# One 448-column value product for the two halves of the exponentials, its halves summed by VectorE, and step orders by phase

## The chip, the cores and the metric

The kernel runs on one core of a Trainium2 chip. The metric is the device time of one execution in microseconds (us), the median of several runs; lower is better. Engines: TensorE (PE, with its weight loads PEld), VectorE (DVE), ScalarE (ACT), GpSimd (POOL), and SyncE (SP), which issues the DMAs.

## What is computed

Two layers of cross attention over a batch of 8, 16 heads of 32 dimensions, 224 queries, 750 keys. Each layer, for each batch entry:

```python
Q, K, V = query @ Wq.T + bq, ctx @ Wk.T + bk, ctx @ Wv.T + bv   # split into 16 heads
scores = einsum('bhqd,bhkd->bhqk', Q, K) / sqrt(32)
attn = softmax(scores)
context = einsum('bhqk,bhkd->bhqd', attn, V)
x = query + context @ Wo.T + bo
out = (x - mean(x)) / sqrt(var(x) + 1e-5) * gamma + beta
```

The second layer takes the first's output as its query and the same `ctx_1024`. Everything is float32.

## The kernel before

**Precision by halves.** Products run in the type fp32r. An operand is split into a rounded part `hi` and the rest `lo = value - hi`. A projection is three passes (lines 545 to 547): hi by hi, hi by lo, lo by hi. The exponentials are split too: ScalarE writes `e_hi` (rounded, line 793) and the full value into `e_ring` (line 796), and GpSimd writes `e_lo = e_ring - e_hi` (line 998; in the last two groups VectorE takes every second one, line 919).

**Tiles and groups.** An item is one batch entry of one layer: 16 items, and a tail (item 16) that finishes the last. An item has 4 groups of 4 heads, so there are 64 groups. The program is a software pipeline in slots, one for each group: in a slot a group is projected, the one before it has its row maxima found (S, M), the one before that its exponentials (X) and value products (Y), and the one before that is normalised (N).

**Steps.** Each engine runs a list of steps for each slot, written out by hand in a table; `Item.at(g)` picks the row. Before the change there are 12 rows: 4 for the first item, 4 for all middle items, 4 for the tail. Steps that don't exist for an item are skipped.
- V0 V1 V2, K0 K1, Q: projections, in two PSUM banks `proj`. TensorE multiplies; ScalarE writes hi, VectorE lo.
- S0 to S7: raw scores, 4 heads by 2 halves of the queries. TensorE writes 2 x 376 columns into one pair of banks (lines 626, 627), VectorE takes the row maximum of 752 columns (line 865). S(n+1) waits on TensorE for the maximum of S(n). M0, M1: TensorE turns the maxima (line 636), ScalarE writes them as rows of `q_stack` (line 786).
- X0 to X11: shifted scores, 2 key tiles of 125 x 224 queries each (line 648), then `e_hi`, `e_ring`, `e_lo`.
- Y0 to Y11: value products, three for each head. Y(n) is four matmuls with 65 columns of weights (32 of V hi, 32 of V lo, a column of ones that gives the softmax's sum): for each of two key tiles `e_hi` (line 663) and `e_lo` (line 664), 224 moving columns each, all added up in `pv`. Y9 to Y11 of a group run in the next slot. Each of the two banks of `pv` holds two heads side by side.
- A0, A1: ScalarE copies one bank of `pv` (two heads, 65 x 448) to `pv_sb` (line 803).
- E0 to E2 (SP): DMAs of `pv_sb` to `pv_wide` and of its sums to `sums`, and the inverted sums back. N0 to N5 (VectorE): reciprocal, adding and scaling, then `a_hi` (line 909) and `a_lo` (line 911).
- O0, O1: output projection of the item before, 512 columns, and the residual; G, F, R, D: layer norm (lines 938 and 945 on VectorE); T: turning the output for layer 2; P: splitting weight and context pieces; W: storing the result; H, L, U: other DMAs of SP.

In an item with an output, O lies in slot 3 and G, F in slot 0 of the next item. Every wait is on a counting semaphore: `pv_done` counts Y steps, `pv_taken` counts copies out of `pv`. Each engine runs its list strictly in order.

Of the kernel before, what the change touches and what calls it, by code (L numbers as in the profile page):

```python
# [13 lines left out]
GROUP = 4  # L14
# [5 lines left out]
def table(*slots):  # L20
# [11 lines left out]

LAG = 3
PE_STEPS = table(
# [51 lines left out]
SP_STEPS = table(  # L86
# [1025 lines left out]
```

## Time and profile before

| | us |
|---|---|
| median of 3 runs (1497.86 to 1500.06) | 1499.13 |
| the profiled execution | 1497.14 |
| its span, first to last instruction | 1495.4 |
| TensorE busy | 1441.6 (96%) |
| VectorE busy | 973.5 (65%) |
| ScalarE busy | 1074.5 (72%) |
| GpSimd busy | 1053.5 (70%) |

What lies around the span is 1.7 us. Matmuls overlap in the pipeline: a matmul of 224 columns is shown as 267 ns long, though the next one starts much sooner. So a busy TensorE says only that its gaps are shorter than that overlap; its rate is read from the starts of successive matmuls.

### The profile page before, as it was taken

To read this page: it belongs to the slowest core of one execution; us is meant where nothing else is said; L and a number is where in the kernel's file an instruction comes from. 1 tells how busy PE (TensorE), PEld (TensorE's weight loads), DVE (VectorE), ACT (ScalarE), POOL (GpSimd) and SP (SyncE) were. 2 spreads that over 40 slices of the span, in tenths; PEclk is the share of its full clock that TensorE was granted. 3 is DMA by queue.
4 is the path that set the end of the run, shared out by engine and by line. 5 is a ranking of instruction groups with operands and counts; after the bars stand their busy time and mean duration, and the time that the engine had idled before them with its cause. 6 is when DMAs were issued, how large, how long until landed. Compare 5 with 4: busy or idle time off the path is not lost.

```text
span 1495.4 us, 31387 instructions
## 1 busy us (share of the span) xinstructions
PE 1441.6 (96%) x10944; PEld 1378.8 (92%) x10944; DVE 973.5 (65%) x1457; ACT 1074.5 (72%) x2354; POOL 1053.5 (70%) x936
## 2 busy tenths in 40 slices
PE   6999999999999999999999999999999999999995
PEld 5899999999999999999999999999999999999983
DVE  4466666767657576676866657666676757657564
ACT  3577777777767777777777777777777777777763
POOL 2477776768677676777767768677777767777663
PEclk9799999999999999999999999999999999999997
DMA  6557646655656646657557566556557457555532
GB/s 181 100 120 124 151 101 119 141 94 139 119 119 128 109 115 121 146 128 154 111 128 156 128 137 134 92 135 110 127 105 132 102 98 156 99 117 132 103 64 56
DMA packets 141323, 180.65 MB, mean 121 GB/s; under 512 B 43240, under 2 KB 96616, under 8 KB 141168
## 3 DMA queue, kind: packets, MB, share of 16 engines
q1 hardware_dynamic: 141168, 178.64, 57.9%
q8 instruction: 90, 1.47, 0.5%
q14 instruction: 65, 0.53, 0.2%
HBM read 56.64 MB, written 11.24 MB: 45 GB/s over the span
## 4 chain that ended last, share of the span: by engine, by line
PE 39%; DMA 4%; SPq 3%; ACT 2%; DVE 1%; issue 1%; POOL 1%; DVEq 0%; POOLq 0%; ACTq 0%
PE proj L545 7%; PE proj L547 7%; PE proj L546 7%; PE sc L648 5%; PE pv L663 5%; PE pv L664 4%; DMA q_stack<-stage_hi 3%; PE sc L626 3%; PE sc L627 2%; SPq L455 2%; SPq L457 1%; POOL e_lo L998 1%; DMA sums<-pv_sb 1%; ACT e_hi L793 1%; ACT e_ring L796 1%
## 5 line engine op out<-in xcount | busy, mean ns | idle before, releaser
L998 POOL TENSOR_TENSOR e_lo<-e_ring,e_hi 125x448 fp32r<-125x448 f32 x756 | 902.6, 1211 | 345.7 <-ACT e_ring L796 276.5
L865 DVE TENSOR_REDUCE row_max<-sc 112x1 fp32r<-112x752 f32 x512 | 479.8, 937 | 359.0 <-PE sc L627 357.3
L793 ACT ACTIVATE e_hi<-sc 125x448 fp32r<-125x448 f32 x768 | 420.9, 548 | 151.9 <-PE pv L664 92.0
L796 ACT ACTIVATE e_ring<-sc 125x448 f32<-125x448 f32 x768 | 424.3, 552 | 1.0 <-DVE e_lo L919 1.0
L663 PE MATMUL pv<-e_hi,v_sb 125*65 125x224 f32 x1536 | 352.4, 267 | 9.5 <-POOL e_lo L998 8.4
L664 PE MATMUL pv<-e_lo,v_sb 125*65 125x224 f32 x1536 | 350.3, 266 | 0.0
L648 PE MATMUL sc<-q_stack,k_stack 128*125 128x224 f32 x1536 | 281.5, 277 | 1.1 <-ACT e_ring L796 0.5
L648 PEld LDWEIGHTS sc<-q_stack,k_stack 128*125 128x125 f32 x1536 | 233.5, 188 | 7.1 <-ACT e_ring L796 4.6
L545 PE MATMUL proj<-w_hi,c_hi 128*125 128x256 f32 x768 | 222.1, 289 | 9.3 <-DVE w_lo L855 6.7
L663 PEld LDWEIGHTS pv<-e_hi,v_sb 125*65 125x65 f32 x1536 | 210.1, 137 | 16.3 <-issue 13.8
L547 PE MATMUL proj<-w_lo,c_hi 128*125 128x256 f32 x768 | 217.5, 283 | 0.0
L546 PE MATMUL proj<-w_hi,c_lo 128*125 128x256 f32 x768 | 217.5, 283 | 0.0
L664 PEld LDWEIGHTS pv<-e_lo,v_sb 125*65 125x65 f32 x1536 | 209.8, 137 | 7.8
L626 PE MATMUL sc<-k_stack,q_stack 96*112 96x376 f32 x512 | 181.0, 353 | 9.9 <-DVE row_max L865 6.5
L545 PE MATMUL proj<-c_hi,w_hi 128*128 128x376 f32 (+1 forms) x512 | 173.3, 339 | 1.4 <-DVE v_sb L874 1.4
L627 PE MATMUL sc<-k_stack,q_stack 96*112 96x376 f32 x512 | 172.6, 337 | 0.0
L547 PE MATMUL proj<-c_lo,w_hi 128*128 128x376 f32 (+1 forms) x512 | 171.4, 335 | 0.0
L546 PE MATMUL proj<-c_hi,w_lo 128*128 128x376 f32 (+1 forms) x512 | 170.8, 334 | 0.0
L779 ACT ACTIVATE stage_hi<-proj,cols 128x224 fp32r<-128x224 f32 (+2 forms) x192 | 101.4, 535 | 82.8 <-PE proj L547 43.6
L545 PEld LDWEIGHTS proj<-w_hi,c_hi 128*125 128x125 f32 x768 | 145.0, 189 | 11.6 <-DVE w_lo L855 7.0
L884 DVE SCALAR_TENSOR_TENSOR stage_lo<-proj,cols,stage_hi 128x224 fp32r<-128x224 f32 (+2 forms) x192 | 103.7, 548 | 68.8 <-ACT stage_hi L779 68.6
L546 PEld LDWEIGHTS proj<-w_hi,c_lo 128*125 128x125 f32 x768 | 145.3, 189 | 0.0
(80 smaller groups left out, 2200.7 us busy)
## 6 DMA issues: line engine op xcount, KB each, us to landing
k_stack<-stage_hi SPq DMA_DIRECT2D x256, 187.5 KB, 4.4
k_stack<-stage_lo SPq DMA_DIRECT2D x128, 187.5 KB, 4.9
raw<-in_ctx_t SPq DMA_DIRECT2D x62, 375.0 KB, 4.1
q_stack<-stage_hi SPq DMA_DIRECT2D x256, 56.0 KB, 4.3
pv_wide<-pv_sb SPq DMA_DIRECT2D x128, 112.0 KB, 2.6
raw<-in_w_pieces SPq DMA_DIRECT2D x28, 256.0 KB, 3.1
q_stack<-stage_lo SPq DMA_DIRECT2D x128, 56.0 KB, 4.1
pv_wide<-inverse SPq DMA_DIRECT2D x64, 112.0 KB, 2.5
```

The source lines that it names most:

```text
L545: nc.tensor.matmul(target, w, a, start=(k == 0), stop=False)
L546: nc.tensor.matmul(target, w2, a, start=False, stop=False)
L547: return nc.tensor.matmul(target, w, a2, start=False, stop=(k == KT - 1))
L626: nc.tensor.matmul(sc[0:QH, 0, 0:SPAN], q, k_stack[0:3 * DK, b, j, 0:SPAN], start=True, stop=True)
L627: nc.tensor.matmul(sc[0:QH, 1, 0:SPAN], q, k_stack[0:3 * DK, b, j, SKV - SPAN:SKV], start=True, stop=True).then_inc(scores_ready, 1)
L648: mm = nc.tensor.matmul(sc[0:KEYS, 2 + c % 2, n * SQ:(n + 1) * SQ], k_stack[:, b, j, ks], q_stack[:, b, j, :], start=True, stop=True)
L663: nc.tensor.matmul(target, values, e_hi[0:KEYS, c % 4, n * SQ:(n + 1) * SQ], start=(kt == 0), stop=False)
L664: mm = nc.tensor.matmul(target, values, e_lo[0:KEYS, c % 4, n * SQ:(n + 1) * SQ], start=False, stop=(kt == NKT - 1))
L793: nc.scalar.activation(e_hi[:, c % 4, :], src, ACT.Exp, scale=SCALE).then_inc(e_hi_act, 1)
L796: nc.scalar.activation(e_ring[0:KEYS, c % 3, :], src, ACT.Exp, scale=SCALE).then_inc(exp_done, 1)
L865: nc.vector.tensor_reduce(row_max[0:QH, j // 2, qt, j % 2:j % 2 + 1], sc[0:QH, 0:2, 0:SPAN], AX.XY, ALU.max).then_inc(max_done, 1)
L998: nc.gpsimd.tensor_tensor(e_lo[:, c % 4, :], e_ring[0:KEYS, c % 3, :], f32(e_hi[:, c % 4, :]), ALU.subtract).then_inc(e_lo_pool, 1)
```

## The change

`e_hi` and `e_lo` become two halves of one tile `e_both`. A value product multiplies both at once: the moving operand is 2 x 224 columns (rounded half, low half) of one key tile, so Y(n) is two matmuls of 448 columns where it was four of 224. The result of a head fills a bank: 224 columns of products with the rounded half and 224 with the low half. VectorE adds the two with a `tensor_reduce` over an axis of length 2 (stride 224 columns) out of PSUM, into `pv_sb`. So step A leaves ScalarE's lists, and VectorE's get A0 to A3, one for each head; `pv_taken` counts 4 to a group instead of 2. TensorE waits at the first product of every head for the head two before it to be taken; before, it waited at every second head for the bank of two heads. A3 of a group runs in the next slot, behind Y11.

The tables have 32 rows, 4 for each of 8 phases: item 0, item 1, items 2 to 6, 7, 8, 9, 10 to 15, and the tail. All lists are new in the order of their steps. `store_result` waits for one half of the output at a time.

```diff
+PHASES = [0, 1, 2, 2, 2, 2, 2, 3, 4, 5, 6, 6, 6, 6, 6, 6, 7]
 PE_STEPS = table(
...
-    "X0 V0 M1 X1 Y9 X2 S0 Y10 V1 Y11 X3 S1 Y0 X4 Y1 X5 S2 K0 S3 K1 M0 Y2 Y3 X6 X7 S4 Y4 Q T0 X8 Y5 Y6 X9 S5 T1 V2 S6 X10 Y7 X11 Y8 S7",
+    "M1 X0 V0 X1 Y9 S0 X2 Y10 Y11 V1 S1 X3 Y0 Y1 X4 S2 X5 K0 S3 Y2 K1 Y3 M0 X6 X7 Y4 S4 Q X8 Y5 X9 S5 V2 S6 Y6 X10 Y7 X11 S7 Y8",
...
 ACT_STEPS = table(
...
-    "X0 M1 V0 P0 X1 X2 X3 A1 V1 X4 D P1 X5 K0 M0 K1 X6 P2 X7 Q T0 A0 X8 X9 P3 T1 V2 X10 X11",
+    "M1 X0 X1 X2 V0 X3 P0 V1 D X4 K0 P1 X5 M0 X6 K1 X7 Q X8 X9 V2 X10 X11",
...
 DVE_STEPS = table(
...
-    "G0 S0 G1 S1 V0 S2 V1 P0 S3 N0 K0 F0 N2 K1 S4 P2 F1 Q S5 S6 N3 V2 S7 N4 N5 P1 P3",
+    "S0 G0 V0 A3 S1 G1 V1 S2 K0 S3 N0 P0 A0 F0 S4 K1 Q S5 A1 S6 N2 F1 S7 N3 V2 A2 N4 N5",
...
         def at(self, g):
-            return g + UNITS * (1 - self.first + self.tail)
+            return g + UNITS * PHASES[self.lo]
...
-        e_hi = sb("e_hi", [KEYS, 4, PAIR], F32R)
-        e_lo = sb("e_lo", [KEYS, 4, PAIR], F32R)
+        e_both = sb("e_both", [KEYS, 4, 2, PAIR], F32R)
+        e_hi, e_lo = e_both[:, :, 0, :], e_both[:, :, 1, :]
...
             def store_result(it, count):
-                sp.wait_ge(out_ready, count)
                 dst = out[it.i - 2 - B] if it.lo > B + 1 else x1[it.i - 2]
                 for t in range(2):
+                    sp.wait_ge(out_ready, count - 1 + t)
                     sp.dma_start(dst[t * QH:(t + 1) * QH, :], y_sb[0:QH, t, :]).then_inc(out_stored, 16)
...
-                pv_count = [(it.i * (2 * UNITS) + 2 * (g - 2)) for g in range(UNITS)]
+                pv_count = [(it.i * (GROUP * UNITS) + GROUP * (g - 2)) for g in range(UNITS)]
...
             def times_values(v, c, gv):
-                if c in (0, 2 * PER_HEAD):
-                    wait(pe, pv_taken, v * 2 - 1 + c // (2 * PER_HEAD))
+                if m == 0:
+                    wait(pe, pv_taken, v * GROUP + (j - 1))
                 hi_ready(pe, v, c)
                 lo_ready(pe, v, c)
                 for n in range(2):
                     kt = 2 * m + n
-                    target = pv[0:VCOLS, j // 2, (j % 2) * SQ:(j % 2 + 1) * SQ]
+                    target = pv[0:VCOLS, j % 2, 0:PAIR].rearrange("p (a q) -> p a q", a=2)
                     values = v_sb[:, gv // 2, kt, GROUP * (gv % 2) + j, :]
-                    nc.tensor.matmul(target, values, e_hi[0:KEYS, c % 4, n * SQ:(n + 1) * SQ], start=(kt == 0), stop=False)
-                    mm = nc.tensor.matmul(target, values, e_lo[0:KEYS, c % 4, n * SQ:(n + 1) * SQ],
-                                          start=False, stop=(kt == NKT - 1))
+                    mm = nc.tensor.matmul(target, values, e_both[0:KEYS, c % 4, :, n * SQ:(n + 1) * SQ],
+                                          start=(kt == 0), stop=(kt == NKT - 1))
                 mm.then_inc(pv_done, 1)
...
-            def take_products(v, n):
-                act.wait_ge(pv_done, v * PAIRS + 2 * PER_HEAD * (n + 1))
-                wait(act, wide_loaded, v * (16 * WIDE_DMAS))
-                wait(act, sums_spread, v * 16)
-                nc.scalar.activation(pv_sb[:, n, :], pv[0:VCOLS, n, 0:PAIR], ACT.Copy).then_inc(pv_taken, 1)
...
+            def take_products(v, j):
+                dve.wait_ge(pv_done, v * PAIRS + PER_HEAD * (j + 1))
+                if j == 0:
+                    wait(dve, wide_loaded, v * (16 * WIDE_DMAS))
+                    wait(dve, sums_spread, v * 16)
+                halves = pv[0:VCOLS, j % 2, 0:PAIR].rearrange("p (a q) -> p q a", a=2)
+                nc.vector.tensor_reduce(pv_sb[:, j // 2, (j % 2) * SQ:(j % 2 + 1) * SQ], halves, AX.X,
+                                        ALU.add).then_inc(pv_taken, 1)
```

The rows shown of the tables are slot 0 of a middle item before, and slot 0 of items 10 to 15 after.

## Rows read from the trace of the kernel before

**Rows 1.** Part 1 of the page: busy time, share, instructions of each engine.
```profile
PE 1441.6 (96%) x10944; PEld 1378.8 (92%) x10944; DVE 973.5 (65%) x1457; ACT 1074.5 (72%) x2354; POOL 1053.5 (70%) x936
```

**Rows 2.** What TensorE waited for, whole span: us in total, times, longest us.
```profile
PE pv L663 <- POOL e_lo L998: 8.4, 22, 1.1
...
PE sc L636 <- DVE row_max L865: 4.4, 6, 1.2
```

**Rows 3.** Busy time in 14 equal stretches of the middle (start:end, length, busy).
```profile
654.00:747.50 93.50, 91.00 (x703) 87.32 (x702) 63.34 (x96) 69.84 (x154) 70.06 (x63) 1.00 0.64 136
...
1215.00:1308.50 93.50, 93.23 (x727) 90.23 (x726) 63.95 (x96) 68.49 (x151) 69.24 (x61) 1.00 0.61 120
...
sum 1308.50, PE 1294.56 PEld 1247.09 DVE 874.31 ACT 972.13 POOL 964.04; mean PE 92.47 PEld 89.08 DVE 62.45 ACT 69.44 POOL 68.86
```

**Rows 4.** The same for the start and the two last stretches.
```profile
0.00:93.50 93.50, 74.75 (x480) 69.40 (x480) 44.97 (x68) 50.45 (x102) 40.21 (x37) 0.91 0.62 141
...
1448.00:1473.00 25.00, 20.59 (x137) 16.54 (x136) 18.57 (x29) 20.20 (x45) 13.94 (x13) 0.93 0.16 42
1473.00:1495.30 22.30, 7.00 (x24) 4.44 (x22) 7.41 (x15) 0.50 (x2) 4.22 (x7) 0.65 0.21 57
```

**Rows 5.** Timeline of TensorE: twelve value products, and the matmul behind them.
```profile
171.93 0.27 PE L663 MATMUL pv<-e_hi,v_sb 125*65 125x224 f32 x1
...
173.16 0.40 PE L626 MATMUL sc<-k_stack,q_stack 96*112 96x376 f32 x1
```

**Rows 6.** The same: twelve matmuls of 376 columns, and the matmul behind them.
```profile
702.89 0.33 PE L545 MATMUL proj<-c_hi,w_hi 128*128 128x376 f32 x1
...
704.95 0.27 PE L648 MATMUL sc<-q_stack,k_stack 128*125 128x224 f32 x1
```

**Rows 7.** The same: 512 columns, the first and the last of sixteen.
```profile
1473.27 0.39 PE L547 MATMUL proj<-w_lo,a_hi 128*112 128x512 f32 x1
...
1476.71 0.39 PE L547 MATMUL proj<-w_lo,a_hi 128*112 128x512 f32 x1
```

**Rows 8.** Groups of the value products: count, busy, mean ns | idle before.
```profile
L663 PE MATMUL pv<-e_hi,v_sb 125*65 125x224 f32 x1536 | 352.4, 267 | 9.5 <-POOL e_lo L998 8.4 <-DVE e_lo L919 1.0
L664 PE MATMUL pv<-e_lo,v_sb 125*65 125x224 f32 x1536 | 350.3, 266 | 0.0
```

**Rows 9.** Groups of ScalarE and VectorE by form.
```profile
L803 ACT ACTIVATE pv_sb<-pv 65x448 f32<-65x448 f32 x128 | 69.8, 546 | 13.1 <-PE pv L664 12.4
```
```profile
L865 DVE TENSOR_REDUCE row_max<-sc 112x1 fp32r<-112x752 f32 x512 | 479.8, 937 | 359.0 <-PE sc L627 357.3
L874 DVE TENSOR_TENSOR v_sb<-proj,v_sb 125x256 fp32r<-125x256 f32 x192 | 79.5, 415 | 13.1 <-ACT v_sb L779 10.9
```

**Rows 10.** VectorE in one item by sets of eight S; the last holds G, F.
```profile
1132.95:1152.93 19.98, 11.27 (x19) 1.00 0.56 104
...
1179.28:1200.81 21.53, 17.25 (x24) 1.00 0.51 102
sum 89.55, DVE 59.43; mean DVE 14.86
```

**Rows 11.** What VectorE waited for, and one of its groups, within 1179.28 to 1200.81.
```profile
DVE row_max L865 <- PE sc L627: 2.1, 4, 0.8
```
```profile
L911 DVE SCALAR_TENSOR_TENSOR a_lo<-pv_wide,cols,a_hi 128x224 fp32r<-128x224 f32 x1 | 1.2, 1227 | 0.0
```

**Rows 12.** Timeline of TensorE: a gap within Y9 to Y11.
```profile
159.16 0.29 PE L663 MATMUL pv<-e_hi,v_sb 125*65 125x224 f32 x1 [0.27 <-POOL e_lo L998]
```

**Rows 13.** Timeline near the end: ScalarE's copies.
```profile
1458.24 0.54 ACT L803 ACTIVATE pv_sb<-pv 65x448 f32<-65x448 f32 x1
...
1460.36 0.57 ACT L803 ACTIVATE pv_sb<-pv 65x448 f32<-65x448 f32 x1
```

**Rows 14.** Timeline of the last work: VectorE's end, and the two stores.
```profile
1490.33 1.41 DVE L945 SCALAR_TENSOR_TENSOR y_sb<-y_sb,rstd,rows 112x512 f32<-112x512 f32 x2 [1.03 <-POOL rstd L1022]
```
```profile
1491.77 0.79 SPq L444 DMA_DIRECT2D out<-y_sb  x2
```

More of the change, by code:

```diff
@@ L182, in does @@
                     return not self.first and g == 3
-                return self.exists(g, 3 if kind == "Y" and n >= PAIRS - LAG or kind == "A" and n else 2)
+                return self.exists(g, 3 if kind == "Y" and n >= PAIRS - LAG or kind == "A" and n == GROUP - 1 else 2)
             if kind in "NE":
@@ L827, in _ @@
                             evacuate(it, g, step)
-                        elif kind == "A":
-                            take_products(u - 2 - n, n)
                         elif kind == "M":
@@ L968, in _ @@
                             exponentials_lo(u - 2, n)
+                        elif kind == "A":
+                            take_products(u - 2 - n // (GROUP - 1), n)
                         elif kind == "G":
```

210 rows, old and new, of tables (ACT_STEPS, DVE_STEPS, PE_STEPS, POOL_STEPS) are left out of this document.

## The prediction

> **What bounds the kernel now.** I read the busy shares first: TensorE is at 96%, the next engine at 72% [rows 1]. A high share alone proves little here, because the shown lengths of matmuls overlap. So I took the stretches next. In the middle, from 93.5 to 1402 us, TensorE is busy for 1294.6 of 1308.5 us, and 14 stretches of equal length lie between 91.0 and 93.2 of 93.5; the clock is full throughout [rows 3]. Then its waits: the largest in total is for `e_lo`, 8.4 us in 22 times, and its six waits for row maxima at M come to 4.4 us [rows 2]. What is not in the middle is the start and the end: in the first 93.5 us TensorE idles 18.8, in the last 47.3 it idles 19.7 [rows 4].
>
> Then the rate, from the starts of successive matmuls. Twelve value products of 224 columns take 173.16 - 171.93 = 1.23 us, 102.5 ns each [rows 5]. Twelve of 376 columns take 2.06 us, 171.7 ns each [rows 6]. Fifteen steps between matmuls of 512 columns take 3.44 us, 229.3 ns each [rows 7]. So a matmul costs nearly what its columns cost: 0.458 ns a column at 224, 0.457 at 376, 0.448 at 512. The reader is to see that TensorE's stream sets the time of the middle, and that this stream is paid by columns, with little paid by instruction.
>
> **The wide product.** It removes 3072 matmuls of 224 columns [rows 8] and adds 1536 of 448; the columns stay the same. No row shows 448 columns. From 224 to 376 the slope is (171.7 - 102.5)/152 = 0.455 ns a column, from 376 to 512 it is (229.3 - 171.7)/136 = 0.424. From the row of 376: 171.7 + 72 x 0.424 = 202.2 ns. From the row of 512: 229.3 - 64 x 0.424 = 202.2. The weights differ (65 columns here, 128 and 112 there), which I can't take apart; 202 is the value I take. Against 2 x 102.5 = 205.0 it saves 3 ns for each of 1536: 4.6 us. The bounds: at 0.458 ns a column the wide product costs 205.2 and saves nothing. At the other end, the clock's full level is 2.4 GHz, where 224 columns last 93.3 ns, so the row of 224 carries 9.2 ns more than its columns; if that is paid once, a wide one costs 186.7 + 9.2 = 195.9 and 9.1 ns are saved, 14.0 us. The second end is far from the row of 512, which carries 229.3 - 213.3 = 16.0 more than its columns, so I stay near 202.
>
> The Trainium skill's page TensorE: Matmul & The Clock Gate, section Back-to-back issue gap, gives N/2.4 + 2.5 ns when warm. By that a pair of 224 would be 191.7 and one of 448 would be 189.2, and the sum 2.5 x 1536 = 3.8 us less. This case's rows disagree on the level (102.5 where the page has 95.8; 229.3 where it has 215.8), and agree that little is to be had.
>
> **ScalarE** loses 128 copies, 69.8 us [rows 9], 72% falling to 67%. In the middle it isn't the bound, so that is worth nothing there. Near the end it is: no projections are left, each X costs it two exponentials, and between 1448 and 1473 it is busy for 20.2 of 25 us, nearly as long as TensorE [rows 4]. Two copies lie among these, 0.54 + 0.57 us [rows 13]. I take 1.1 us off; none if GpSimd's `e_lo` is late instead, for which TensorE also waits.
>
> **VectorE** gets 256 reductions (64 groups by 4 heads), 65 x 448 in, 224 out, from PSUM. The nearest rows are the reduction of 752 columns, 937 ns, and the subtraction of 256 columns, 415 ns, both from PSUM [rows 9]. The line through them is 1.05 ns a column, so 448 columns cost 415 + 192 x 1.05 = 617 ns: 158 us in all, and the share goes from 65% to 76%. The bounds are 415 ns, if writing 224 results sets it, and 937 or more, if the stride of 224 columns slows the read. Per slot that is 2.5 us (1.7 to 3.7).
>
> Where does it lie? A set of eight S lasts 20.0 us with 11.3 busy in a light slot: 8.7 idle, and 2.5 fit. In the set that holds G and F it is 17.25 busy in 21.53 [rows 10], and of the 4.3 idle only 2.1 are waits for TensorE [rows 11]; the other 2.2 are gaps between instructions. So 19.4 + 2.5 = 21.9 us of VectorE stand against 21.5 us: the cover is just used up in this one set of the four, in each of the 14 items that have it in the middle. There `a_lo` takes 1227 ns [rows 11]. What queues behind an inserted A is the next S's maximum, and TensorE's next S and M wait for that. If only the excess is paid, it is 0.4 us x 14 = 5.6 us. If the 2.1 us of waits stay as well (each S must come before its maximum), it is 2.5 us x 14 = 35 us. Against that, the lists are ordered anew: after, F1 lies behind S6 and A2 behind S7, and the loads of slots 1 to 3 can take what slips, as the item as a whole has VectorE busy 59.4 of 89.6 us [rows 10], 69.4 with the A steps.
>
> **The new waits on `pv`.** TensorE at Y0, Y3, Y6, Y9 waits for the head two before. A head's three Y steps come every fourth of a slot, some 5.5 us (22.4 us a slot, a fourth of the item's 89.6, over 4), and in the lists each A stands well ahead of the head that needs it, so VectorE has some 5 us for 0.6 of work. Free, unless VectorE is late as above. E0 of SP and the sums behind it wait for A3 instead of ScalarE's A1; A3 may stand behind one S, so up to 0.9 us later. N0 runs several steps behind, and the results are wanted a slot later, except at the end, where nothing stands ahead of A3: 0.62 for ScalarE's 0.55, +0.1 us.
>
> **The order by phase.** Over the 14 stretches TensorE idles 13.9 us, and the best stretch idles 0.27, the worst 2.5 [rows 3]. So lists made for each phase could give back up to 13.9 - 14 x 0.27 = 10.1 us; small gaps hidden under the overlap come on top. One kind repeats, a wait for GpSimd's `e_lo` within Y9 to Y11: a gap of 0.27 us is shown for it [rows 12], one of the 22 [rows 2]. The same lists have to make room for A on VectorE, which is what TensorE's waits at M are for already. I set the two against one another: -5.6 gained of these 10.1, +5.6 paid in the heavy set, 0 in sum.
>
> **The store.** The last two DMA issues take 0.79 us and start when both halves are finished [rows 14]. After, the first is issued while VectorE finishes the second half (0.7 us), so 0.4 us less.
>
> **The sum.** -4.6 - 1.1 + 0.1 + 0 - 0.4 = -6.0 us against the profiled execution's 1497.1 (span 1495.4 and 1.7 around it): 1491.1. The median of the runs shown is 1499.1, 2.0 above it, so 1493 us.
>
> **The rivals.**
> 1. VectorE becomes the bound in the set with G and F. For it: 21.9 against 21.5 us, and TensorE's waits for maxima at M. Against it: half-empty neighbours. From 0.4 us lost a set beyond what I set off, the gain of 6 is gone; at 1 us net in each of 14 sets it is +14 - 6 = 1507, at the full 2.5 it is +35 - 6 = 1528. Chance 0.25 for slower than 1502. The skill's page VectorE: DVE Perf Modes, section Rules for kernel authors, speaks on this side: it calls a reduction on a hot path the slowest kind of VectorE work. Its table gives 120 + 448 cycles at 0.96 GHz, 592 ns by estimate, and 256 of these would be 151 us, near the 158 above.
> 2. The columns are all that is paid: 205 for 205, and new waits eat the rest. 1497 to 1500, chance 0.2. For it: 0.458 and 0.457 ns a column at two widths.
> 3. A wide product pays the fixed part once, and the new lists win back most of TensorE's idle time: -14.0 - 5 - 1.4 = 1479; two thirds of it 1485.5. Chance 0.15.
> 4. The forecast, 1487 to 1497, chance 0.4.
>
> **How the numbers follow.** Two runs of this kernel can be told apart from about 0.2%, 3 us. Slower is rival 1, 0.25. Faster is rival 3 and most of the forecast, and a little of the others' edge: 0.53. The same is what is left, 0.22. The range reaches from rival 3's two thirds, less a little, to rival 1's lower case: 1482 to 1509, leaving out about 0.2. The forecast's own range is 1487 to 1497.
>
> **What would show it.** In the changed kernel's timeline, twelve Y's worth of starts: 202 ns a wide product if I am right, 205 or 196 for the rivals. The reduction's group: 256 times 617 ns; ScalarE's busy time down by 70 us, VectorE's up by about 158. In the windows of the middle, TensorE busy 92 to 93 of 93.5 as before (the wide matmuls' overlap still hides small gaps). VectorE's waits for TensorE should fall from 357 us [rows 9] by about 150. If the waits of TensorE for `row_max` or for `pv_sb` come to more than 10 us, rival 1 holds. The prediction is wrong if the read with stride costs far more than 617 ns, if a wide product with its two pieces streams slower than 0.458 ns a column, or if the new lists stall TensorE at places that these rows don't show, such as the DMAs of `q_stack` behind ScalarE's and SP's new orders.

## The result and the profile after

The kernel after takes 1522.38 us (median of 4 runs, 1520.88 to 1524.57), the kernel before 1498.54 on the same chips (4 runs). The ratio is 1.0159, 95% interval 1.0141 to 1.0176: 24 us slower, and outside the range. The profiled execution of after has a span of 1522.8 us, where before has 1495.4, so the traces show a little more than the medians, 27.4 us.

Part 1 of the page of after, which answers to [rows 1]:

```profile
PE 1449.3 (95%) x9408; PEld 1282.9 (84%) x9408; DVE 1076.1 (71%) x1713; ACT 1026.1 (67%) x2226; POOL 1081.1 (71%) x936
```

The groups of after by line (busy us, mean ns of one | idle before, what ended it): the wide product, the row maximum, the new reduction, `a_lo`, and GpSimd's low half. They answer to [rows 8, 9]:

```profile
L765 PE MATMUL pv<-e_both,v_sb 125*65 125x448 f32 x1536 | 420.8, 370 | 12.7 <-POOL e_both L1102 10.0 <-ACT e_both L894 0.9 <-DVE e_both L1011 0.7
L957 DVE TENSOR_REDUCE row_max<-sc 112x1 fp32r<-112x752 f32 x512 | 479.4, 936 | 232.8 <-PE sc L729 230.3
L1021 DVE TENSOR_REDUCE pv_sb<-pv 65x224 f32<-65x448 f32 x256 | 155.4, 610 | 12.6 <-PE pv L765 12.0 <-DMA sums<-pv_sb 0.4
L1003 DVE SCALAR_TENSOR_TENSOR a_lo<-pv_wide,cols,a_hi 128x224 fp32r<-128x224 f32 x64 | 47.4, 740 | 0.6
L1102 POOL TENSOR_TENSOR e_both<-e_ring,e_both 125x448 fp32r<-125x448 f32 x756 | 927.6, 1243 | 346.1 <-ACT e_ring L897 271.9 <-ACT e_both L894 38.7 <-PE pv L765 26.4
```

The reductions came as foreseen: 610 ns each, 155.4 us in all, and VectorE's wait for TensorE at the maxima fell from 357.3 to 230.3 us. By these groups VectorE had the room. The rate of the wide product is in the timeline of TensorE after (start, length), eight of them and what follows, to be read like [rows 5]:

```profile
172.43 1.81 PE L765 MATMUL pv<-e_both,v_sb 125*65 125x448 f32 x8
174.07 0.27 PE L738 MATMUL sc<-ident,row_max 112*2 112x112 f32 x2
```

Eight take 174.07 - 172.43 = 1.64 us: 205 ns each, exactly the two of 102.5 ns that one replaces, and 205 ns is the median over all 1536. Nothing is saved.

What TensorE waited for after (us in total, times, longest), which answers to [rows 2]:

```profile
PE sc L728 <- DVE row_max L957: 14.9, 26, 1.1
PE pv L765 <- POOL e_both L1102: 10.0, 18, 0.9
...
PE sc L728 <- ACT q_stack L887: 5.5, 12, 1.9
PE sc L750 <- ACT e_ring L897: 4.8, 13, 0.6
...
PE sc L738 <- DVE row_max L957: 3.0, 3, 1.9
```

Before, the first of these stood at 6.5 us (9 times), the second at 8.4, the one for `q_stack` at 1.3 and the one for `e_ring` at 0.5. So the waits grew for VectorE and ScalarE, and a little for GpSimd. Of the lines left out, those for `a_lo` (6.4 us) and `w_lo` (6.2) stood there before with 6.3 and 6.7.

Where along the span? I cut both traces where the first score matmuls of items 0, 2, 7, 10 and 15 start (their slot 1). Columns: stretch, length, busy PE, PEld, DVE, ACT, POOL, granted clock, DMA share, GB/s. Before:

```profile
28.87:208.41 179.54, 170.61 (x1262) 162.52 (x1261) 109.86 (x161) 125.87 (x273) 118.52 (x103) 0.95 0.61 123
208.41:658.34 449.93, 445.95 (x3442) 429.38 (x3442) 301.51 (x446) 332.67 (x733) 329.10 (x292) 1.00 0.60 122
658.34:932.46 274.12, 267.71 (x2057) 257.13 (x2057) 183.60 (x274) 205.50 (x451) 203.69 (x181) 1.00 0.62 135
932.46:1377.49 445.03, 442.10 (x3402) 425.99 (x3401) 298.13 (x445) 327.57 (x721) 327.21 (x290) 1.00 0.58 117
1377.49:1495.30 117.81, 96.77 (x680) 86.52 (x679) 69.08 (x112) 70.41 (x158) 65.93 (x61) 0.92 0.40 77
```

After:

```profile
29.49:211.46 181.97, 170.89 (x1094) 151.24 (x1093) 119.84 (x189) 120.55 (x261) 120.86 (x103) 0.95 0.60 120
211.46:670.74 459.28, 449.65 (x2960) 400.01 (x2960) 330.50 (x525) 316.35 (x691) 339.22 (x291) 1.00 0.60 119
670.74:957.44 286.70, 272.57 (x1773) 241.31 (x1773) 202.99 (x323) 198.77 (x429) 211.61 (x183) 0.99 0.61 129
957.44:1403.25 445.81, 441.58 (x2922) 394.67 (x2921) 331.33 (x525) 311.63 (x681) 332.93 (x291) 1.00 0.59 117
1403.25:1522.80 119.55, 96.31 (x558) 78.56 (x557) 80.06 (x132) 66.32 (x146) 67.44 (x62) 0.91 0.41 76
```

The reader is to compare the second column. The start costs 0.6, items 0 and 1 cost 2.4, items 2 to 6 cost 9.4, items 7 to 9 cost 12.6, items 10 to 14 cost 0.8, the rest 1.7. The wide product and the reduction are the same in every item, and each of items 10 to 14 has a set with G and F. What differs between items is the list, and that items 2 to 9 alone have the turning steps T. These are single executions: the traces of experiments 3, 4 and 15, which have the lists of after, show 177.4 to 182.4 us for items 0 and 1, 456.4 to 459.3 for items 2 to 6 and 284.4 to 285.3 for items 7 to 9, so the 2.4 us of items 0 and 1 lie within this scatter. That made the two theories to test, numbered as in the expectations: **theory 1**, VectorE's added work costs time everywhere, and the lists differ only in how well they hide it; **theory 2**, the new lists of items 0 to 9 are worse.

The starts of TensorE's matmuls say the same. I summed what each step between two starts takes above the median of its kind, where that is over 0.12 us. In items 2 to 6 this gives 5.9 us (12 delays) before and 17.0 (46) after; in items 7 to 9, 8.2 (11) and 20.4 (39). The differences, 11.1 and 12.2, are about those of the stretches: the loss is some 60 more small delays, mostly ahead of Y (3.1 and 2.6 us before, 8.8 and 6.0 after) and of S (0.3 and 1.4 before, 5.6 and 8.4 after). The view of waits shows only the part of each that the overlap of matmuls leaves.

### The profile page after: what moved, and what is told of

It reads as the page before. It is cut to its first block and busy times, and to the rows that moved or that the text cites. A ratio compares the mean times of both kernels' runs of the same rounds, so it can differ in the third digit from the quotient of the medians.

```text
span 1522.8 us, 28380 instructions
## 1 busy us (share of the span) xinstructions
PE 1449.3 (95%) x9408; PEld 1282.9 (84%) x9408; DVE 1076.1 (71%) x1713; ACT 1026.1 (67%) x2226; POOL 1081.1 (71%) x936
## 5 line engine op out<-in xcount | busy, mean ns | idle before, releaser
L1102 POOL TENSOR_TENSOR e_both<-e_ring,e_both 125x448 fp32r<-125x448 f32 x756 | 927.6, 1243 | 346.1 <-ACT e_ring L897 271.9
L957 DVE TENSOR_REDUCE row_max<-sc 112x1 fp32r<-112x752 f32 x512 | 479.4, 936 | 232.8 <-PE sc L729 230.3
L894 ACT ACTIVATE e_both<-sc 125x448 fp32r<-125x448 f32 x768 | 424.1, 552 | 197.5 <-PE sc L750 157.5
L765 PE MATMUL pv<-e_both,v_sb 125*65 125x448 f32 x1536 | 420.8, 370 | 12.7 <-POOL e_both L1102 10.0
L750 PEld LDWEIGHTS sc<-q_stack,k_stack 128*125 128x125 f32 x1536 | 258.3, 189 | 49.0 <-ACT e_ring L897 13.2
L765 PEld LDWEIGHTS pv<-e_both,v_sb 125*65 125x65 f32 x1536 | 192.6, 138 | 50.3 <-issue 14.4
L728 PE MATMUL sc<-k_stack,q_stack 96*112 96x376 f32 x512 | 182.6, 357 | 23.3 <-DVE row_max L957 14.9
L1021 DVE TENSOR_REDUCE pv_sb<-pv 65x224 f32<-65x448 f32 x256 | 155.4, 610 | 12.6 <-PE pv L765 12.0
L649 PEld LDWEIGHTS proj<-w_lo,c_hi 128*125 128x125 f32 x768 | 144.6, 188 | 0.0
```

The costliest lines, as they stand in the source:

```text
L649: return nc.tensor.matmul(target, w, a2, start=False, stop=(k == KT - 1))
L728: nc.tensor.matmul(sc[0:QH, 0, 0:SPAN], q, k_stack[0:3 * DK, b, j, 0:SPAN], start=True, stop=True)
L750: mm = nc.tensor.matmul(sc[0:KEYS, 2 + c % 2, n * SQ:(n + 1) * SQ], k_stack[:, b, j, ks], q_stack[:, b, j, :], start=True, stop=True)
L765: mm = nc.tensor.matmul(target, values, e_both[0:KEYS, c % 4, :, n * SQ:(n + 1) * SQ], start=(kt == 0), stop=(kt == NKT - 1))
L894: nc.scalar.activation(e_hi[:, c % 4, :], src, ACT.Exp, scale=SCALE).then_inc(e_hi_act, 1)
L957: nc.vector.tensor_reduce(row_max[0:QH, j // 2, qt, j % 2:j % 2 + 1], sc[0:QH, 0:2, 0:SPAN], AX.XY, ALU.max).then_inc(max_done, 1)
```

## The experiments

**1. The new lists without the wide product.** Products stay at 224 columns in two tiles, and ScalarE copies as before; A0 and A1 are put into the new lists by one rule.

```diff
 ACT_STEPS = table(                                  # row of items 10 to 15, slot 0
-    "M1 X0 X1 X2 V0 X3 P0 V1 D X4 K0 P1 X5 M0 X6 K1 X7 Q X8 X9 V2 X10 X11",
+    "M1 X0 X1 X2 V0 A1 X3 P0 V1 D X4 K0 P1 X5 M0 X6 K1 X7 Q X8 A0 X9 V2 X10 X11",
```

> The new lists of steps alone: products of 224 columns and the copies of pv on ScalarE as before, VectorE without any A. Theory 1 (VectorE's 256 reductions stand ahead of row maxima and TensorE waits): the time falls back to 1497 to 1503 us. Theory 2 (the new order of steps itself makes TensorE wait, whatever VectorE carries): 1515 to 1522 us.

Measured: 1534.65 us, ratio 1.0235 (1.0207 to 1.0263). That is outside both expected ranges. With no reduction on VectorE it is slower still than after, so the new lists can lose time without VectorE's added work. But the copies stand where a rule put them in lists made without them, and items 10 to 14 take 450.7 us here for 445.8, so it doesn't price the lists.

**2. The old lists with the wide product.** Twelve rows as before; A0 to A3 go into VectorE's rows behind the first S that follows the Y they need, A1 and A0 leave ScalarE's. VectorE's row of slot 2 of a middle item:

```diff
+    "V0 S0 V1 S1 A3 N0 S2 K0 S3 P0 N2 K1 Q S4 A0 S5 N3 N4 S6 A1 N5 S7 A2 V2 P1 P2 P3",
```

> The other half: the 12 old rows of steps, with the wide product and the reductions A0 to A3 put into VectorE's old lists behind the first S that follows their last product. Theory 1: 1512 to 1530 us, since VectorE carries the same 155 us more. Theory 2: 1495 to 1503 us, since the order of the other steps is that of before.

Measured: 1565.16 us, 1.0440 (1.0417 to 1.0464), again outside both ranges. More than half of the loss comes from one place, as experiment 5 shows. VectorE's timeline here (start, length, and in brackets the idle time before it and what ended it):

```profile
334.03 0.61 DVE L921 TENSOR_REDUCE pv_sb<-pv 65x224 f32<-65x448 f32 x1
...
338.09 0.20 DVE L887 RECIPROCAL sums<-sums 112x8 f32<-112x8 f32 x1 [3.45 <-DMA sums<-pv_sb]
338.21 0.89 DVE L857 TENSOR_REDUCE row_max<-sc 112x1 fp32r<-112x752 f32 x1
```

And TensorE's:

```profile
339.15 0.42 PE L628 MATMUL sc<-k_stack,q_stack 96*112 96x376 f32 x1 [2.33 <-DVE row_max L857]
```

N0 wants the sums that SP moves by DMA once A3 is done. Before, the copy A1 ran on ScalarE, and in slot 2 VectorE stood idle ahead of N0 for 0.81 us in the mean; now A3 stands on VectorE itself, right ahead of N0, and VectorE stands idle for 3.47 us in the mean while the sums are moved. The next maximum and TensorE's next S queue behind N0. This is where the prediction spoke of "N0 runs several steps behind": in this row it is the next step.

**3. After, with narrow products.**

```diff
-                    mm = nc.tensor.matmul(target, values, e_both[0:KEYS, c % 4, :, n * SQ:(n + 1) * SQ],
-                                          start=(kt == 0), stop=(kt == NKT - 1))
+                    for a in range(2):
+                        mm = nc.tensor.matmul(pv[0:VCOLS, j % 2, a * SQ:(a + 1) * SQ], values,
+                                              e_both[0:KEYS, c % 4, a, n * SQ:(n + 1) * SQ],
+                                              start=(kt == 0 and a == 0), stop=(kt == NKT - 1 and a == 1))
```

> The changed kernel with each wide product taken apart into two of 224 columns, rounded half and low half still side by side in the bank; nothing else differs. A wide product was shown with 205 ns from start to start, two narrow ones took 205 before. If the wide product saves or costs nothing by itself: 1520 to 1525 us. If its length costs something (a third theory): 1505 us or less.

Measured: 1521.16 us, 1.0157 (1.0134 to 1.0181), as expected for a width that does nothing; after has 1.0159. The width is worth nothing that these intervals (each some 3 us wide either way) can show, and the rate of the starts says why.

**4. After, with a short A.** It leaves out all but 8 of the 224 columns that A should write.

```diff
-                nc.vector.tensor_reduce(pv_sb[:, j // 2, (j % 2) * SQ:(j % 2 + 1) * SQ], halves, AX.X,
-                                        ALU.add).then_inc(pv_taken, 1)
+                nc.vector.tensor_copy(pv_sb[:, j // 2, (j % 2) * SQ:(j % 2) * SQ + 8],
+                                      pv[0:VCOLS, j % 2, 0:8]).then_inc(pv_taken, 1)
```

> The changed kernel with each A cut to a copy of 8 columns (it leaves out the rest of pv_sb, which is filled with ones once at the start; waits and semaphores are the same). VectorE sheds some 0.4 us in each of 256 A, about 105 us. Theory 1: 1500 to 1507 us. Theory 2: 1517 to 1522 us.

Measured: 1516.20 us, 1.0119 (1.0099 to 1.0139). A lasts 151 ns for 610, so 118 us leave VectorE, and the time falls by (1.0159 - 1.0119) x 1498.5 = 6 us; the two intervals leave some 4 us either way. That is just below the range of theory 2. Items 2 to 6 (459.3 us) and 7 to 9 (285.3) keep nearly all they had lost. So the length of A is about a fourth of the 24 us, and theory 2 is left with the larger part.

**5. The old lists, N0 three steps later** (VectorE's rows of slot 3 of item 0, and of slot 2 of the middle items).

```diff
-    "V0 S0 A3 K0 K1 N0 S1 N2 P0 S2 V1 S3 A0 N3 Q S4 N4 S5 A1 P2 S6 V2 S7 A2 N5 P1 O0 O1 P3",
+    "V0 S0 A3 K0 K1 S1 P0 S2 N0 V1 S3 N2 A0 N3 Q S4 N4 S5 A1 P2 S6 V2 S7 A2 N5 P1 O0 O1 P3",
-    "V0 S0 V1 S1 A3 N0 S2 K0 S3 P0 N2 K1 Q S4 A0 S5 N3 N4 S6 A1 N5 S7 A2 V2 P1 P2 P3",
+    "V0 S0 V1 S1 A3 S2 K0 S3 N0 P0 N2 K1 Q S4 A0 S5 N3 N4 S6 A1 N5 S7 A2 V2 P1 P2 P3",
```

> The kernel on the old lists with the wide product and VectorE's A, but with N0 (the reciprocal, which waits for the DMA that follows A3) moved in slot 2 from just behind A3 to behind S3. In the run without this move TensorE lost 2.6 us ahead of S3 in each of 15 items. If that is VectorE held at N0: 1565 less 35 to 40, so 1522 to 1532 us. If it is VectorE's load by itself: 1555 to 1565 us.

Measured: 1525.93 us, 1.0190 (1.0160 to 1.0220), as expected if VectorE is held at N0: these two moves give back (1.0440 - 1.0190) x 1498 = 37 us. VectorE's wait for the sums fell, by the view of waits, from the first line to the second:

```profile
DVE sums L887 <- DMA sums<-pv_sb: 82.8, 38, 3.9
```

```profile
DVE sums L887 <- DMA sums<-pv_sb: 24.0, 21, 3.4
```

Part of the gain is TensorE's clock: the mean granted clock of the whole trace is 0.978 in experiment 2 and 0.986 here. And items 7 to 9 take 276.5 us with the old rows, 10 us less than with their own new ones.

**6. The lists of items 10 to 15 for items 1 to 9,** with the steps that these lack (T, P, L) merged in by rule.

```diff
-    "X0 Y9 M1 V0 X1 Y10 S0 X2 Y11 X3 V1 S1 Y0 X4 X5 Y1 S2 K0 S3 K1 M0 X6 Y2 Q Y3 S4 X7 Y4 T0 X8 Y5 S5 V2 S6 X9 Y6 Y7 X10 T1 X11 Y8 S7",
+    "M1 X0 V0 X1 Y9 S0 X2 Y10 Y11 V1 S1 X3 Y0 Y1 X4 S2 X5 K0 S3 Y2 K1 Y3 M0 X6 X7 Y4 T0 S4 Q X8 Y5 X9 S5 V2 S6 Y6 X10 T1 Y7 X11 S7 Y8",
```

> The changed kernel with the lists of items 10 to 15 used for items 1 to 9 as well; steps that those lists lack (T, P, W, U and the like) are put in behind the same neighbour as in each item's own list. Theory 2 in its narrower form (the lists written for items 1 to 9 are worse than those for 10 to 15, whatever the load): items 2 to 6 fall from 91.6 us each to 90 or less, and the time to 1503 to 1513 us. Its rival (the turning steps T and the weight pieces P of these items cost it in any list): 1518 to 1526 us.

Measured: 1561.79 us, 1.0430 (1.0403 to 1.0458); items 2 to 6 take 480.1 us. Both expectations missed. The waits name the place:

```profile
PE proj L800 <- DVE y_sb L1047: 14.3, 15, 2.8
```

T0 wants the normalised output (F, which VectorE's row has late in the slot), and the list made for items without T has TensorE wait for it. Here a list is good for its own set of steps alone; the run doesn't price the new lists. Experiment 9 tests this reading.

**7. Before, with Y11 one step later in slot 3 and the store by halves.**

```diff
-    "V0 X0 X1 M1 Y9 Y10 Y11 S0 V1 X2 S1 K0 X3 ...
+    "V0 X0 X1 M1 Y9 Y10 S0 V1 Y11 X2 S1 K0 X3 ...
-                sp.wait_ge(out_ready, count)
+                    sp.wait_ge(out_ready, count - 1 + t)
```

> The kernel before with two small edits: in slot 3 of the middle items TensorE does Y11 behind S0 and V1 instead of ahead of S0, and the two stores of a result are issued one at a time as each half is finished. In the kernel before Y11 waits 0.43 us for GpSimd's e_lo in each item. If the wait is only moved out of TensorE's way: 0.43 x 14 = 6 us less and 0.4 for the store, 1492 to 1495 us. If S0's maximum or V1's bank then comes late instead: 1498 to 1503 us.

Measured: 1496.84 us (10 runs), 0.9992 (0.9977 to 1.0007): no difference, so neither expectation holds. TensorE's wait for `e_lo` fell from 8.4 to 3.4 us, and two others grew, the one for the DMA to `q_stack` from 1.9 to 4.5 us and this one, which had 2.9:

```profile
PE proj L545 <- DVE stage_lo L884: 5.1, 11, 1.6
```

A wait that the view shows isn't by itself time that a better order wins.

**8. The late lists for slots 1 to 3 of items 2 to 9,** where no T has to be merged in; slot 0 keeps its own rows.

```diff
-    "X0 V0 M1 V1 Y9 X1 S0 Y10 X2 Y11 Y0 S1 X3 K0 S2 Y1 X4 X5 Y2 S3 Q M0 Y3 X6 X7 S4 K1 X8 Y4 Y5 S5 Y6 X9 V2 S6 Y7 Y8 X10 X11 S7",
+    "X0 V0 M1 Y9 X1 Y10 V1 S0 X2 Y11 X3 Y0 S1 K0 X4 S2 X5 Y1 Y2 X6 S3 Q M0 Y3 X7 K1 S4 Y4 X8 Y5 X9 S5 V2 Y6 S6 X10 Y7 Y8 X11 S7",
```

> The changed kernel with only slots 1 to 3 of items 2 to 9 on the lists of items 10 to 15 (weight pieces put in where their own lists have them); slot 0, which holds the turning steps T, keeps its own lists. Theory 2a (the lists of slots 1 to 3 of these items are simply worse, with Y10 and Y11 ahead of GpSimd's e_lo): items 2 to 6 fall by 1.5 to 2 us each, items 7 to 9 by 2 to 4, the time to 1503 to 1512 us. Theory 2b (what slot 0 needs for T costs these items their time): 1518 to 1526 us.

Measured: 1514.46 us, 1.0112 (1.0091 to 1.0134), between the two ranges. Items 2 to 6 take 452.4 us for 459.3: seven of their 9.4 come back by the order alone. Items 7 to 9 don't: 288.9 for 286.7, at a granted clock of 0.98 in place of 0.99.

**9, 10, 11. Without the turn.** T is left out, in the late lists, in before and in after.

```diff
-    "X0 Y9 M1 V0 ... S4 X7 Y4 T0 X8 Y5 S5 V2 S6 X9 Y6 Y7 X10 T1 X11 Y8 S7",
+    "X0 Y9 M1 V0 ... S4 X7 Y4 X8 Y5 S5 V2 S6 X9 Y6 Y7 X10 X11 Y8 S7",
```

> The kernel late_lists_early (items 1 to 9 on the lists of items 10 to 15, T put in by rule) with the steps T left out on all engines: layer 2 takes its queries from the input instead of the turned output of layer 1, everything else is done. If TensorE's waits at T and behind it (4.3 us in each of items 2 to 6) are the whole of that kernel's loss: items 2 to 6 take 88 to 89.5 us each and the time is 1500 to 1512 us. If VectorE's load is what it waits for: still above 1530.

> The kernel before with the steps T left out in the same way. It prices T on the old lists: eight matmuls at 95 ns in each of 8 items are 6.1 us of TensorE, and with the waits at M that go with these items 10 to 15 us: 1484 to 1492 us.

> The changed kernel with the steps T left out in the same way, its lists else as they are. Theory 2b: it gives back what the change cost and more than the kernel before does by the same edit, 1490 to 1500 us. Theory 2a: the lists keep their waits at Y10, Y11 and S, and it gives back only T's own 6 to 10 us, 1511 to 1516 us.

Measured: 1509.47 us, 1.0068 (1.0043 to 1.0094); 1488.33, 0.9934 (0.9913 to 0.9955); 1511.94, 1.0086 (1.0063 to 1.0109). All three lie in the range of one of their expectations. The turn costs before 0.7% and after 1.0159 - 1.0086 = 0.7%, each to 0.2 or 0.3%, so it isn't what makes after slower as a whole. By the traces it has a part in items 2 to 6: without T these take 450.4 us for 459.3 in after and 446.3 for 449.9 in before, 8.9 us against 3.6, and TensorE's delays over 0.12 us fall from 17.0 to 12.0 us in after and stay at 5.9 in before. So about 5 of the 9.4 us of items 2 to 6 hang on how their new lists make room for T. In items 7 to 9 they don't: 2.3 us against 3.3. With the late lists and no T items 2 to 6 take 447.1 us, which bears out the reading of experiment 6.

**12. Mixed lists.** Own lists in items 0, 1 and 10 to the end, and in slot 0 of items 2 to 6; late rows in slots 1 to 3 of items 2 to 6; the old rows (with A, and N0 later) in items 7 to 9. Each was the best seen for its items, with the rows of GpSimd and SP that go with it.

```diff
 PE_STEPS = table(                                   # item 7, slot 1
-    "V0 X0 M1 V1 Y9 S0 Y10 X1 Y11 X2 S1 K0 X3 S2 Y0 X4 S3 Y1 X5 K1 M0 Y2 Y3 X6 Q X7 X8 S4 Y4 V2 S5 X9 Y5 Y6 Y7 S6 X10 X11 Y8 S7",
+    "V0 X0 V1 M1 X1 Y9 Y10 S0 Y11 X2 X3 Y0 S1 K0 X4 S2 Y1 X5 Y2 X6 S3 Q M0 K1 Y3 S4 X7 Y4 Y5 X8 S5 X9 V2 S6 X10 X11 Y6 Y7 S7 Y8",
```

> The changed kernel with, for every stretch of items, the lists that stood best in the profiles so far: its own for items 0, 1, 10 to 15 and the tail; for items 2 to 6 its own slot 0 and slots 1 to 3 of items 10 to 15; for items 7 to 9 the old lists with A put in and N0 moved. Summing the item lengths of those profiles gives 1494 us of span, 1496 to 1500 us. If the loss is in how the lists of items 2 to 9 are ordered, it comes within 5 us of the kernel before. If a list costs its neighbours what it saves itself: 1508 us or more.

Measured: 1507.74 us (6 runs), 1.0071 (1.0054 to 1.0089). The same cut as above, from items 2 to 6 on, of the profiled execution:

```profile
206.62:658.87 452.25, 445.08 (x2962) 398.73 (x2961) 336.38 (x525) 316.45 (x692) 331.78 (x292) 1.00 0.61 121
658.87:935.82 276.95, 268.56 (x1769) 237.38 (x1768) 200.63 (x323) 195.45 (x428) 201.14 (x181) 1.00 0.62 133
935.82:1382.20 446.38, 441.54 (x2922) 394.84 (x2922) 331.08 (x525) 311.99 (x681) 332.90 (x291) 1.00 0.60 117
```

The order alone, with the same instructions, is worth (1.0159 - 1.0071) x 1498.5 = 13 us, to some 4 us. In this trace items 2 to 9 take 16.8 us less than in that of after, but it is the fastest of the six runs, 3.8 us below their median, and the trace of after the slowest of its four. The parts don't add up to the 1496 to 1500 us that the lengths of the items had promised; the time lies just under the 1508 of "a list costs its neighbours what it saves itself". TensorE's delays over 0.12 us fall to 9.9 us (17 of them) in items 2 to 6 and to 11.1 (17) in items 7 to 9.

**13, 14. The short A in the mixed and in the old lists** (the edit of experiment 4).

> The same, with each A cut to a copy of 8 columns (the rest of pv_sb is left out). What VectorE's length of A costs on these lists: 0 to 3 us if it lies beside TensorE's stream, 6 us or more if it delays row maxima.

> The kernel old_lists_n0_later (old lists, A put in by rule, N0 moved; 27 us over the kernel before) with each A cut to a copy of 8 columns. If the length of the reductions ahead of V1 and S2 in slot 0 is what costs there: down by 15 to 25 us, to 1501 to 1511. If it is that VectorE stands still at A until the value products of a head are done: 1518 us or more.

Measured: 1499.47 us (10 runs), 1.0019 (1.0008 to 1.0031); and 1505.79, 1.0065 (1.0045 to 1.0085). The length of A is worth 1.0071 - 1.0019 = 0.5%, 8 us, in the mixed lists ("6 us or more if it delays row maxima"), and 1.0190 - 1.0065 = 1.25%, 19 us, in the old ones (expected 15 to 25), which weren't made for it. What is left with A nearly free is 3 us, and no kernel with the new product is faster than before.

**15. After, with one step of item 9 moved.** Items 7 to 9 were still unexplained. In after TensorE has its longest wait there, for `q_stack`, and ScalarE's timeline shows what held ScalarE: P0, whose piece of the weights lands late, stands ahead of M0.

```profile
869.98 0.63 ACT L849 ACTIVATE w_hi<-raw 128x512 fp32r<-128x512 f32 x1 [3.07 <-DMA raw<-in_w_pieces]
...
871.84 0.53 ACT L887 ACTIVATE q_stack<-sc 2x448 fp32r<-2x448 f32 x1
```

```profile
872.51 0.39 PE L728 MATMUL sc<-k_stack,q_stack 96*112 96x376 f32 x1 [1.93 <-ACT q_stack L887]
```

```diff
-    "X0 X1 V0 M1 X2 V1 X3 X4 X5 K0 X6 P0 Q X7 M0 K1 X8 X9 X10 P1 X11 V2",
+    "X0 X1 V0 M1 X2 V1 X3 X4 X5 K0 X6 Q X7 M0 K1 P0 X8 X9 X10 P1 X11 V2",
```

> The kernel after, with one step moved in item 9, slot 1: ScalarE's P0 (rounding a piece of the weights, whose DMA lands 3.1 us after ScalarE comes to it) from ahead of Q, X7 and M0 to behind K1, and VectorE's P0 behind Q. In the trace of after TensorE waits 1.9 us for M0's q_stack there, and then runs at half clock for 3.7 us. Theory (a late transfer in ScalarE's list, and the clock that falls behind the wait, make item 9 the longest of all, 97.1 us): item 9 falls by the wait and by half of the slow stretch, 1.9 + 1.8 = 3.7 us, to about 93.4, no slice of it shows a clock under 0.98, and the whole falls by 0.2%, from 1.0159 to about 1.0135. Rival (the wait only moves: X8 behind P0, or the products of its head, come late instead): item 9 stays above 96 us and the ratio at 1.016, with a new wait of TensorE for ScalarE's or GpSimd's exponentials in the same slot.

Measured: 1521.40 us, 1.0163 (1.0145 to 1.0181): no difference. Item 9 falls from 97.1 to 95.2 us, under the 96 of the rival but not to 93.4; the wait of 1.9 us and the low clock are gone, and 0.93 us ahead of Q and 0.55 ahead of S3 in the next slot, which the trace of after doesn't show, take part of it back. The traces of experiments 3 and 4 have item 9 at 95.5 and 95.1 with after's own row, so this one wait is an accident of that execution in part. Apart from it the excess of these three items lies in many delays under 1.2 us each, no single one of which I can name as its cause; it stays open.

## Why the prediction was wrong, step by step

**The sum of the loss.** Of 24 us, the order of the lists in items 2 to 9 is 13 (experiment 12), the length of A 6 to 8 (4 and 13), each to some 3 or 4 us, and about 3 to 5 stay for what is left with a short A and better lists (13); no run says where these lie. The width of the product gives nothing back.

**The step that failed: "The order by phase", "-5.6 gained of these 10.1, +5.6 paid in the heavy set, 0 in sum".** The payment was right in size for the sets where it is made. In the heavy set of items 10 to 14 the steps of TensorE take 0.3 us above their medians before, 0.70 after (the median of the five items), 0.69 with the mixed lists and 0.21 with these and a short A: about 0.4 to 0.5 us for A in each, as in "it is 0.4 us x 14 = 5.6 us". That A costs 6 to 8 us in all, near these 5.6, is partly luck. In items 2 to 6 a short A changes nothing (459.3 us with either, and 0.26 us above the medians in the heavy set with either); the price lies in items 10 to 14 (445.8 us for 443.5), in items 7 to 9 (286.7 for 285.3), at the end, where 0.1 had been counted, and perhaps in items 0 and 1 (182.0 for 179.4, within their scatter). Here is one such place, slot 0 of item 12. VectorE after, then TensorE:

```profile
1114.43 0.41 DVE L966 TENSOR_TENSOR v_sb<-proj,v_sb 125x256 fp32r<-125x256 f32 x1
1114.77 0.61 DVE L1021 TENSOR_REDUCE pv_sb<-pv 65x224 f32<-65x448 f32 x1
1115.30 0.92 DVE L957 TENSOR_REDUCE row_max<-sc 112x1 fp32r<-112x752 f32 x1
```

```profile
1114.41 0.34 PE L729 MATMUL sc<-k_stack,q_stack 96*112 96x376 f32 x1
1116.28 0.43 PE L728 MATMUL sc<-k_stack,q_stack 96*112 96x376 f32 x1 [0.28 <-DVE row_max L957]
```

The scores end at about 1114.75, the maximum could start then, and starts 0.55 us later behind A. This is rival 1's mechanism, "What queues behind an inserted A is the next S's maximum", at the price of the forecast, not of the rival.

The gain was the error. I took from [rows 3] that TensorE's idle time is there to be won, and that new lists would win half. In items 10 to 14 the new lists do win something: with a short A these take 443.5 us, where before they took 445.0. In items 2 to 9 they lost 13 us. Nothing in the rows spoke for the sign: the idle time says what a perfect list could give, and nothing of what the written one gives. The rows of the tables in the diff could have been walked through for the other phases as I did for the heavy set. My own doubt, that "the new lists stall TensorE at places that these rows don't show", is what happened. The clearest repeated place is in the late part of an item. After, TensorE at Y11 in slot 3 of item 3, and GpSimd ahead of it:

```profile
345.44 0.59 PE L765 MATMUL pv<-e_both,v_sb 125*65 125x448 f32 x2 [0.65 <-POOL e_both L1102]
```

```profile
340.48 4.82 POOL L1102 TENSOR_TENSOR e_both<-e_ring,e_both 125x448 fp32r<-125x448 f32 x3
```

Before, the same step waits 0.27 us:

```profile
337.79 0.29 PE L663 MATMUL pv<-e_hi,v_sb 125*65 125x224 f32 x1 [0.27 <-POOL e_lo L998]
```

By the starts it is 0.81 us for 0.43. TensorE's row has Y9 to Y11 in nearly the old place; what is late is GpSimd. The three low halves shown, X9 to X11, take 4.82 us, where three that nothing stretches take 3.5 (1.15 each). VectorE's new row has N3, N4 and N5 beside them and N2 beside X8, and N2, N3 and N5 take two operands from SBUF; by the old row only N5 meets a low half there. In the mean of items 2 to 6, X8 to X11 of slot 2 take 2.18, 1.71, 1.90 and 1.29 us after, with a short A nearly the same, and 1.15, 1.92, 1.15 and 1.15 before; with the late rows all four take 1.15 to 1.20. In slot 3 of items 2 to 6 the steps of TensorE take 1.69 us above their medians in an item (1.40 of it ahead of Y), 1.61 with a short A, 0.42 with the late rows: the order makes it, and A's length doesn't. That the stretched low halves are the whole of it is read from the traces, not tested by a run of its own.

**The wide product** (-4.6, or 4.3 by the unrounded 2.8 ns): its term is 0. It is the bound of the same paragraph, "at 0.458 ns a column the wide product costs 205.2 and saves nothing", and rival 2's condition. The slope from 376 to 512 columns doesn't hold at 448: with 65 columns of weights the cost goes on at 0.458 ns a column. The Trainium skill, page TensorE: Matmul & The Clock Gate, section Back-to-back issue gap, has for the isolated gap of a single matmul a fixed 2.5 ns beside N/2.4, by which, as an estimate, a pair would cost 191.7 and a wide one 189.2 ns; this trace has 205.0 and 205.

**ScalarE's 1.1 us at the end, the end's +0.1, the store's -0.4.** The stretch from item 15's first scores to the end grew from 117.8 to 119.5 us. The store does start early, its first issue lying beside VectorE's second half:

```profile
1518.36 1.41 DVE L1047 SCALAR_TENSOR_TENSOR y_sb<-y_sb,rstd,rows 112x512 f32<-112x512 f32 x2 [1.03 <-POOL rstd L1126]
```

```profile
1519.14 0.98 SPq L546 DMA_DIRECT2D out<-y_sb  x2
```

But with a short A the stretch is 117.0 in after and 117.1 in the mixed lists: A on VectorE's path costs 2.5 us here, where I had counted 0.1 for it. The rest, 117.8 to 117.0, is a gain of 0.8 us for the forecast's 1.5. TensorE waits at M for a maximum that stands behind a half of F and A:

```profile
1484.82 1.63 DVE L1047 SCALAR_TENSOR_TENSOR y_sb<-y_sb,rstd,rows 112x512 f32<-112x512 f32 x1
1486.38 0.61 DVE L1021 TENSOR_REDUCE pv_sb<-pv 65x224 f32<-65x448 f32 x1
1486.92 0.92 DVE L957 TENSOR_REDUCE row_max<-sc 112x1 fp32r<-112x752 f32 x1
```

```profile
1487.89 0.35 PE L738 MATMUL sc<-ident,row_max 112*2 112x112 f32 x2 [1.89 <-DVE row_max L957]
```

**Right:** the reduction (617 foreseen, 610 measured); VectorE's waits for TensorE down by 127 us ("by about 150"); "If the waits of TensorE for `row_max` or for `pv_sb` come to more than 10 us, rival 1 holds": they come to 14.9 + 3.0 for `row_max` and 0.5 for `pv_sb`, so rival 1's mark is met, while the experiments give its mechanism 6 to 8 of the 24 us. That mark was badly chosen, since a worse order of S shows as a wait for `row_max` too. **Missed besides:** ScalarE's busy time fell by 48 us for 70, and VectorE's rose by 103 for 158. About 27 us of the second are operations on SBUF that grew shorter (`a_lo` 740 ns for 890); the rest is that the shown lengths of neighbours overlap, as above, where A starts at 1114.77 and the operation before it ends at 1114.84.

## What to carry to other kernels

Idle time in a trace bounds what a new order can win; it is no evidence that a given order wins it. Walk each new list past the old one, for each kind of item, before giving it a term. When an operation moves to another engine's list, look at what on that engine waits, by way of a transfer, for the operation itself: here one reciprocal too close behind cost 37 us, twice the 19 us that the length of the added work cost in the same lists. See what a new order puts side by side on two engines, too: low halves of 1.15 us grew to 2.18 beside VectorE's work on SBUF. And when matmuls are merged to save instructions, first see from starts at two widths that there is a fixed part to save.

## What the runs showed of the hardware

- A wait of TensorE can cost more than itself. After the 1.93 us in item 9, ahead of which TensorE was busy for all of the 4.00 us from 866 to 870, the clock fell to the lower level, by the windows of after (clock is the column behind the busy times, 1.00 for 2.4 GHz, 0.50 for 1.2):

```profile
866.00:870.00 4.00, 4.00 (x29) 3.75 (x29) 2.05 (x4) 0.93 (x4) 2.00 (x2) 1.00 0.37 100
870.00:872.40 2.40, 0.58 (x4) 0.26 (x2) 0.99 (x2) 2.35 (x6) 0.46 (x1) 1.00 0.71 225
872.40:873.40 1.00, 0.89 (x4) 0.73 (x5) 0.28 (x1) 0.56 (x1) 0.68 (x1) 0.80 0.00 0
873.40:876.20 2.80, 2.80 (x12) 2.33 (x11) 1.53 (x3) 1.83 (x4) 0.88 (x1) 0.50 0.01 3
876.20:878.00 1.80, 1.80 (x16) 1.80 (x15) 0.94 (x1) 0.13 (x1) 1.42 (x2) 0.94 0.95 197
```

  Over the last three stretches 0.2 + 1.4 + 0.1 = 1.7 us of work are lost, by estimate from these rows, on top of the 1.93. The trace of experiment 2 has a granted clock of 0.50 from 340 to 343 us, behind the wait of 2.33 us that is shown there. Not every such wait is followed by it: the same wait comes in each of the middle items of that trace, and the clock falls behind some of them only.
- A reduction over two halves 224 columns apart, out of PSUM, costs 610 ns for 448 columns, on the line through 415 ns for 256 and 937 for 752: the stride costs nothing that these rows show. The Trainium skill, page VectorE: DVE Perf Modes, in the table of its section The TRN2 errata — SBUF-src ops pay a fixed extra latency per instruction, gives 120 cycles beside the columns for a read from PSUM, so 120 + 448 cycles at 0.96 GHz, 592 ns by estimate, and the measurement lies 3% above it.
- VectorE's operations with two operands in SBUF and GpSimd's low halves stretch one another, and reads from PSUM don't take part. In the trace of after, from 300 to 400 us, GpSimd's e_both takes 1136 ns at least, 1154 in the median and 2185 at most, and `a_lo` 438, 440 and 809, while the row maximum has 936 in the mean of the whole trace. Over the whole trace, 367 of the 756 low halves have nothing of VectorE beside them but operations that take an operand from PSUM, or nothing at all, and take 1129 to 1177 ns; those beside an operation with two SBUF inputs take up to 2706. The Trainium skill, page SBUF — State Buffer, section SBUF: two separate sides, calls the pair of ports that the two engines share an exclusive lock, and names VectorE's operations with two SBUF inputs against a GpSimd operation that reads SBUF, as e_both does; these numbers agree.
